# The first units of a fused attention kernel: stand-in matmuls, half loads in another order, statistics one unit later

## The chip, the cores and the metric

One Trainium2 chip, eight NeuronCores. Each core runs the same program on one tile of 128 query rows (two batches of 512 rows make eight tiles). A core's engines are TensorE (PE, matmuls; PEld is its weight load), VectorE (DVE), ScalarE (ACT), GpSimd (POOL) and SyncE (SP), which here issues all loads. The metric is device time of the slowest core in microseconds. Three runs of the kernel before took 426.22, 426.82 and 427.5 us, median 426.82.

## The reference, cut to what matters

x is (2, 512, 1024), the context (2, 1024, 1024). Four steps add to x one after another:

```python
x = x + fake_quant(layernorm(x)) @ fake_quant(ctx)              # 8-bit rounding of both sides
x = x + moe_linear(layernorm(x))                                # W_base and 8 experts of rank 16, best 2
x = x + cross_attention(layernorm(x), ctx)                      # 32 query heads, 8 key/value heads of 128
x = x + gated_bottleneck(layernorm(x))                          # 64 experts of 8 columns, best 16
```

The cross attention's keys and values are ctx @ Wk.T and ctx @ Wv.T and don't depend on x, so a core can work on them before x is there.

## The kernel before, in words

All products are in f16, each operand split into a high and a low half (high = f16(a), low = f16(a - high)); a product of 128x128 by 128x512 takes three matmuls (high-high, high-low, low-high, `PASSES`). ScalarE writes high halves, VectorE low halves.

The first 16 units are V: unit u multiplies context tile t (128 rows, transposed, 8 chunks of 128 columns) with the weight block V0 (u 0 to 7, b = 0) or V1 (u 8 to 15), 8 chunks x 3 passes = 24 matmuls a unit, into one of three banks of PSUM. A weight block comes in four pieces of 512 KB, two chunks a piece. After the V units come K and Q units, then the attention by heads. Each engine's program is an order written out by hand; waits are on semaphores that the producing instruction counts up.

The beginning, which the change touches:

- Loads (SyncE, L416 to L442): two context tiles and two weight pieces in halves of 256 KB, alternating; then the third tile and the third and fourth piece whole; the constants `qp` and the norm weights `nw` (L427, L428); context tiles 3 and 4, each after a wait until an earlier tile's buffer is free; x (L431); further tiles alternating with rows of the context for the first step.
- Splitting (ScalarE L580 to L592, VectorE L827 to L845) in the order of the loads. Behind it on VectorE stand small constants from `qp` and `nw` (L847 to L858), context tile 3, then per unit `unit(u)` (reads the bank of unit u; low half of V) and `between(u)` (other work placed there).
- Statistics of x's rows and normalising are VectorE's `between(0)`; the linear step of the 8-bit rounding is ScalarE's `between(1)` (L538), the rounding VectorE's `between(2)` (L779), the last step ScalarE's `between(2)` (L542). TensorE turns the result in `between(5)` (L1110).
- TensorE (L1231 to L1237): 20 stand-in matmuls of ones into bank 7 (`warm`, L1055), whose results nobody reads; then units 0 to 2 by weight piece: two pieces for units 0 and 1, two pieces for unit 2, then pieces 2 and 3 for all three; after that whole units. A unit u from 3 on needs the bank of unit u - 3 to be read.

`start_lo` and `start_hi` count first halves, `ct_lo`, `ct_hi`, `w_lo`, `w_hi` whole tiles and pieces.

Of the kernel before, what the change touches and what calls it, by code (L numbers as in the profile page):

```python
# [9 lines left out]
ALU = mybir.AluOpType  # L10
# [4 lines left out]
P = 128  # L15
# [43 lines left out]
UNIT_BANKS = 3  # L59
STARTS = 2  # L60
WARM_UP = 20
LAST_UNIT = {(k, b): u for u, (k, b, _) in enumerate(UNITS)}
# [92 lines left out]
def build(nc, x, ctx_kn, ctx_t, mask, quant, wblk, wra, lora_b, bias, normw, wqr, keys_t, out):  # L155
    with ExitStack() as mem:
        def sem(name):
            return mem.enter_context(nc.semaphore(name))
# [112 lines left out]
        def zt_turned(half):  # L271
            return zt_bank.rearrange("p (k n) -> p k n", k=BC)[:, half * BC // 2:(half + 1) * BC // 2, :]


        const_in, const_set, x_in, bias_in, mask_in, router_in = (
            sem(n) for n in ("const_in", "const_set", "x_in", "bias_in", "mask_in", "router_in"))
        w_in = [sem(f"w_in{r}") for r in range(RING_W)]
        w_hi, w_lo = sem("w_hi"), sem("w_lo")

        w_start, ct_start = ([[sem(f"{kind}_start{n}_{half}") for half in range(2)] for n in range(STARTS)]  # L280
                             for kind in ("w", "ct"))
        start_hi, start_lo = sem("start_hi"), sem("start_lo")
# [52 lines left out]

        def loads_before(n, ring):

            return n // ring + (n % ring >= STARTS)

# [51 lines left out]
        with nc.Block() as block:  # L391

            @block.sync
            def _(sp):
# [20 lines left out]

                for n in range(STARTS):  # L416
                    for half in range(2):
                        cols = start_columns(half)
                        sp.dma_start(ct_f[n][:, cols], ctx_t[n, :, cols]).then_inc(ct_start[n][half], 16)  # L419
                        first = n * PIECE + half * PIECE // 2  # L420
                        sp.dma_start(staged(n)[:, cols], wblk[ITEMS[0][1], :, first:first + PIECE // 2])\  # L421
                            .then_inc(w_start[n][half], 16)
# [46 lines left out]
            def _(act):  # L469
                def high(q):  # L470
                    item, c = SPLITS[q]
                    if c == 0:
                        slot_free(act, ITEMS[item][0])
                    act.wait_ge(w_in[q % RING_W], 16 * loads_before(q, RING_W))
                    if ITEMS[item][0] == "O7":
                        nc.scalar.activation(parts(q, 0), staged(q), ACT.Copy, scale=WSC,
                                             accum_out=w_sum[:, c:c + 1]).then_inc(w_hi, 1)
                    else:
                        nc.scalar.activation(parts(q, 0), staged(q), ACT.Copy, scale=WSC).then_inc(w_hi, 1)  # L479

                def ctx_high(t):
                    act.wait_ge(ct_in[t % RING_T], 16 * loads_before(t, RING_T))
                    nc.scalar.activation(ctx_tile(0, t), ct_f[t % RING_T], ACT.Copy)\
                        .then_inc(ct_hi, 1)
# [47 lines left out]
                def between(u):  # L532
# [46 lines left out]

                for n in range(STARTS):  # L580
                    for half in range(2):
                        cols = start_columns(half)
                        act.wait_ge(ct_start[n][half], 16)
                        nc.scalar.activation(ctx_tile(0, n)[:, cols], ct_f[n][:, cols], ACT.Copy)\
                            .then_inc(ct_hi if half else start_hi, 1)
                        act.wait_ge(w_start[n][half], 16)
                        nc.scalar.activation(parts(n, 0)[:, cols], staged(n)[:, cols], ACT.Copy, scale=WSC)\
                            .then_inc(w_hi if half else start_hi, 1)
                for n in range(STARTS, PIECES):
                    if n < RING_T:  # L590
                        ctx_high(n)
                    high(n)  # L592

                for t in range(RING_T, CTX_EARLY):
# [59 lines left out]
            def _(dve):  # L654
# [171 lines left out]
                link(nc.vector.memset(pick[:, :], -BIG))  # L826
                for n in range(STARTS):  # L827
                    for half in range(2):
                        cols = start_columns(half)
                        if half:  # L830
                            dve.wait_ge(ct_hi, n + 1)
                        else:
                            dve.wait_ge(start_hi, 2 * n + 1)
                        nc.vector.tensor_tensor(ctx_tile(1, n)[:, cols], ct_f[n][:, cols], ctx_tile(0, n)[:, cols],
                                                ALU.subtract).then_inc(ct_lo if half else start_lo, 1)
                        if half:
                            dve.wait_ge(w_hi, n + 1)
                        else:
                            dve.wait_ge(start_hi, 2 * n + 2)
                        nc.vector.scalar_tensor_tensor(parts(n, 1)[:, cols], staged(n)[:, cols], WSC, parts(n, 0)[:, cols],  # L840
                                                       ALU.mult, ALU.subtract).then_inc(w_lo if half else start_lo, 1)
                for n in range(STARTS, PIECES):
                    if n < RING_T:
                        ctx_low(n)
                    low(n)  # L845
# [10 lines left out]

                link(nc.vector.tensor_tensor(wqk[:, :], nw[:, 0:1], nw[:, 1:2], ALU.mult))
                link(nc.vector.tensor_scalar(wqk[:, :], wqk[:, :], float(P) ** -0.5, None, ALU.mult))  # L858

# [185 lines left out]
            def _(pe):  # L1045
# [22 lines left out]
                def turn_rows(banks, done):  # L1068
                    for c in range(2):
                        turn_half(banks, c, done)  # L1070

                def unit(u, chunks=range(KC)):
# [4 lines left out]
                    if u < STARTS and chunks[-1] < KC // 2:  # L1077
                        pe.wait_ge(start_lo, 2 * u + 1)
                    elif kind == "V" and b == 0:
                        pe.wait_ge(ct_lo, t + 1)  # L1080
# [4 lines left out]
                    for k in chunks:  # L1085
                        if u == 0 and k < 2 * STARTS and k % 2 == 0:
                            pe.wait_ge(start_lo, k + 2)
                        elif (new and k % 2 == 0) or (u == 0 and k < 2 * STARTS):
                            lo_wait(pe, FIRST[name] + k // 2)
# [126 lines left out]
                def share(g, n, heads=range(HG)):  # L1216
# [172 lines left out]
```

## Time and profile before

| | |
|---|---|
| runs | 426.22, 426.82, 427.5 us, median 426.82 |
| profiled execution | 427.26 us |
| its span, slowest core (4) | 425.5 us (cores: 423.8 to 425.5) |
| TensorE busy | 415.1 us, 98% |
| VectorE busy | 353.7 us, 83% |
| ScalarE busy | 271.3 us, 64% |
| loads and stores | 62.36 MB, mean 147 GB/s |

The span runs from the first to the last instruction of a core; the device time also holds what lies around it. Busy time is a share of the whole span. A matmul's end is modelled and matmuls overlap, so a matmul's listed duration is longer than the step from one to the next.

### The profile page before, as it was taken

The numbers are of one execution on the slowest core, as the hardware profiler recorded it, in microseconds if no ns is written. First come the engines' busy times: TensorE is split into PE (matmuls) and PEld (weight loads), VectorE is DVE, ScalarE is ACT, GpSimd is POOL, SyncE is SP. The second block draws the span as 40 slices with busy tenths as digits, with TensorE's granted clock in tenths as the row PEclk, the third lists the DMA queues.
The fourth block names the chain that finished last, engine by engine and source line by source line (L and its number), as shares of the span: only waits on it lengthen the run. The fifth ranks groups of instructions, "written<-read, shape, count | busy, mean of one in ns | idle before, by whom it ended". The sixth has DMA issues, their size and how long they took to land.

```text
span 425.5 us, 6125 instructions; the slowest of 8 cores (423.8 to 425.5 us)
## 1 busy us (share of the span) xinstructions
PE 415.1 (98%) x2187; PEld 216.6 (51%) x2187; DVE 353.7 (83%) x779; ACT 271.3 (64%) x538; POOL 1.3 (0%) x10
## 2 busy tenths in 40 slices
PE   6999999999999999999999999999999999999996
PEld 2344444454454455555545555555555555556664
DVE  1577998891599999799995988989999898989983
ACT  3546956242346654666645868889989898899530
POOL 1000000000000000000000000000000000000000
PEclk9899999999999999999999999999999999999999
DMA  7965979381726767476761330453445453546301
GB/s 140 322 231 129 349 203 293 94 201 70 173 74 172 200 173 178 120 174 189 166 181 42 99 100 5 144 135 101 145 116 154 133 157 102 151 122 171 101 2 49
DMA packets 18350, 62.36 MB, mean 147 GB/s; under 512 B 2320, under 2 KB 2704, under 8 KB 18320
## 3 DMA queue, kind: packets, MB, share of 16 engines
q1 hardware_dynamic: 18320, 61.98, 52.8%
q8 instruction: 17, 0.28, 0.3%
q14 instruction: 13, 0.11, 0.1%
HBM read 61.45 MB, written 0.52 MB: 146 GB/s over the span
## 4 chain that ended last, share of the span: by engine, by line
PE 88%; DVE 6%; DMA 3%; SPq 1%; issue 1%; ACT 0%; DVEq 0%
PE psum L1092 46%; PE psum L1051 14%; PE psum L1169 9%; PE psum L1198 7%; PE psum L1184 6%; DMA stage<-in_wblk 3%; PE psum L1103 2%; DVE w_mem L659 1%; PE psum L1211 1%; DVE c_mem L930 1%; DVE w_mem L867 1%; PE psum L1123 1%; SPq L421 1%; PE psum L1065 1%; SPq L419 1%
## 5 line engine op out<-in xcount | busy, mean ns | idle before, releaser
L1092 PE MATMUL psum<-w_mem,c_mem 128*128 128x512 f16 x768 | 171.5, 381 | 3.9 <-DVE w_mem L840 3.2
L1092 PEld LDWEIGHTS psum<-w_mem,c_mem 128*128 128x128 f16 x768 | 75.1, 98 | 93.5 <-DVE w_mem L840 4.1
L659 DVE SCALAR_TENSOR_TENSOR w_mem<-stage,w_mem 128x1024 f16<-128x1024 f32 x86 | 102.6, 1220 | 4.0 <-ACT w_mem L479 3.4
L479 ACT ACTIVATE w_mem<-stage 128x1024 f16<-128x1024 f32 x82 | 84.3, 1068 | 5.2 <-DMA stage<-in_wblk 5.2
L526 ACT ACTIVATE junk<-psum 128x128 bf16<-128x128 f32 x96 | 25.2, 280 | 51.5 <-PE psum L1092 51.5
L1169 PE MATMUL psum<-k_mem,q_mem 128*128 128x512 f16 x192 | 46.7, 379 | 0.4 <-DVE stat L867 0.4
L867 DVE CUSTOM_DVE_ANT_0 w_mem<-psum,maskt 128x1024 f32<-128x1024 f32 x32 | 39.0, 1220 | 8.6 <-issue 8.3
L620 ACT ACTIVATE c_mem<-psum 128x512 f16<-128x512 f32 x64 | 34.7, 597 | 17.8 <-PE psum L1184 17.7
L1051 PE MATMUL psum<-w_mem,h_mem 128*128 128x512 f16 x192 | 44.0, 379 | 0.7 <-DVE h_mem L885 0.7
L1092 PE MATMUL psum<-w_mem,ht 128*128 128x512 f16 x192 | 42.9, 379 | 0.0
L930 DVE TENSOR_TENSOR c_mem<-psum,c_mem 128x512 f16<-128x512 f32 x64 | 41.1, 684 | 0.6 <-ACT c_mem L620 0.6
L565 ACT ACTIVATE w_mem<-w_mem,stat 128x1024 f32<-128x1024 f32 x32 | 37.0, 1155 | 3.7 <-DVE stat L867 3.7
L1198 PE MATMUL psum<-c_mem,v_mem 128*128 128x512 f16 x168 | 38.6, 379 | 0.0
L517 ACT ACTIVATE v_mem<-psum 128x512 f16<-128x512 f32 x16 | 9.5, 592 | 38.6 <-PE psum L1092 38.6
L1184 PE MATMUL psum<-ident,w_mem 128*128 128x128 f32 x256 | 33.2, 273 | 0.0
L1184 PEld LDWEIGHTS psum<-ident,w_mem 128*128 128x128 f32 x256 | 30.0, 140 | 6.2
L1169 PEld LDWEIGHTS psum<-k_mem,q_mem 128*128 128x128 f16 x192 | 18.6, 98 | 21.7 <-DVE stat L867 0.6
L1092 PEld LDWEIGHTS psum<-w_mem,ht 128*128 128x128 f16 x192 | 18.8, 98 | 21.1
L1051 PEld LDWEIGHTS psum<-w_mem,h_mem 128*128 128x128 f16 x192 | 18.6, 98 | 20.0 <-issue 0.9
L578 ACT ACTIVATE w_mem<-w_mem,stat 128x1024 f32<-128x1024 f32 x25 | 28.8, 1152 | 0.0
L730 DVE SCALAR_TENSOR_TENSOR v_mem<-psum,v_mem 128x512 f16<-128x512 f32 x16 | 11.0, 687 | 17.2 <-ACT v_mem L517 17.2
L1198 PEld LDWEIGHTS psum<-c_mem,v_mem 128*128 128x128 f16 x168 | 16.0, 98 | 17.7 <-DVE xa L892 1.1
(165 smaller groups left out, 386.1 us busy)
## 6 DMA issues: line engine op xcount, KB each, us to landing
stage<-in_wblk SPq DMA_DIRECT2D x94, 512.0 KB, 5.3
k_mem<-in_ctx_kn SPq DMA_DIRECT2D x8, 512.0 KB, 5.7
v_mem<-in_ctx_t SPq DMA_DIRECT2D x6, 512.0 KB, 9.0
v_mem<-in_ctx_t SPq DMA_DIRECT2D x4, 256.0 KB, 8.4
stage<-in_wblk SPq DMA_DIRECT2D x4, 256.0 KB, 8.6
stage<-in_wra SPq DMA_DIRECT2D x1, 544.0 KB, 6.9
xa<-in_x SPq DMA_DIRECT2D x1, 512.0 KB, 10.8
stage<-in_lora_b SPq DMA_DIRECT2D x1, 512.0 KB, 5.9
```

Source lines behind the costliest of these rows:

```text
L479: nc.scalar.activation(parts(q, 0), staged(q), ACT.Copy, scale=WSC).then_inc(w_hi, 1)
L565: nc.scalar.activation(prob[r], prob[r], ACT.Exp, bias=stat[:, 0, r:r + 1], scale=-1.0, accum_out=stat[:, 1, r:r + 1]).then_inc(exped, 1)
L578: nc.scalar.activation(prob[r], prob[r], ACT.Copy, scale=stat[:, 2, r:r + 1]).then_inc(normed[0], 1)
L620: nc.scalar.activation(pt[g % 2][0][:, 4 * c:4 * c + 4, i * P:(i + 1) * P], turn_bank[c].rearrange("p (k n) -> p k n", k=4), ACT.Copy).the ...
L659: nc.vector.scalar_tensor_tensor(parts(q, 1), staged(q), WSC, parts(q, 0), ALU.mult, ALU.subtract)\
L867: nc.vector.tensor_tensor_reduce(out=prob[r].rearrange("p (n w) -> p n w", n=2), in0=psum[:, score_bank(t):score_bank(t) + 2, :], in1=mask ...
L930: nc.vector.tensor_tensor(part[1], turn_bank[c].rearrange("p (k n) -> p k n", k=4), part[0], ALU.subtract).then_inc(p_lo, 1)
L1051: ins = nc.tensor.matmul(dst, left[k][l], right[k][r], start=(first and k == 0 and (l, r) == PASSES[0]), stop=(last and k == n - 1 and (l, ...
L1092: ins = nc.tensor.matmul(bank[u % UNIT_BANKS], left, w[r][:, k, :], start=(k == 0 and (l, r) == PASSES[0]), stop=(k == KC - 1 and (l, r) = ...
L1169: ins = nc.tensor.matmul(bank[score_bank(t) + n], qt[l][:, t, :], kt[r][:, g, n * W512:(n + 1) * W512], start=((l, r) == PASSES[0]), stop= ...
L1184: ins = nc.tensor.transpose(turn_bank[c][:, j * P:(j + 1) * P], prob[t % RING_E][:, k * P:(k + 1) * P], ident[:, :])
L1198: ins = nc.tensor.matmul(value_bank(g), v[l][:, g // HG, k, g % HG * P:(g % HG + 1) * P], pt[g % 2][r][:, k, :], start=(k == 0 and (l, r) ...
```

## The change

`STARTS` goes from 2 to 4, `WARM_UP` from 20 to 30, and a list gives the order of all first loads, now 14 halves (three context tiles, four weight pieces), in which ScalarE and VectorE split them too. TensorE takes single chunks instead of pairs for the first four chunks, in another order, with three stand-ins behind each of the first two. `nw` is loaded later, and what is computed from it moves to `between(9)` on VectorE. The constants' load goes behind context tile 3, whose load waits for the first tile's second half. Statistics, linear step and last step of the rows move one unit later; the rounding stays in `between(2)`.

```diff
-STARTS = 2
-WARM_UP = 20
+STARTS = 4
+FIRST_HALVES = (("ct", 0, 0), ("w", 0, 0), ("ct", 1, 0), ("w", 0, 1), ("ct", 2, 0), ("w", 1, 0), ("w", 1, 1),
+                ("ct", 0, 1), ("w", 2, 0), ("w", 2, 1), ("ct", 1, 1), ("ct", 2, 1), ("w", 3, 0), ("w", 3, 1))
+WARM_UP, FILL = 30, 3
...
-                for n in range(STARTS, PIECES):
-                    if n < RING_T:
-                        load_ctx_t(n)
-                    load_w(n)
+                load_ctx_t(RING_T)
                 sp.dma_start(qp[:, :], quant).then_inc(const_in, 16)
-                sp.dma_start(nw[:, :], normw).then_inc(const_in, 16)
-                load_ctx_t(RING_T)
                 load_ctx_t(RING_T + 1)
                 sp.dma_start(xa[:, :], x).then_inc(x_in, 16)
...
                 load_w(8)
+                sp.dma_start(nw[:, :], normw).then_inc(norm_in, 16)
...
-                    if u == 1:
+                    if u == 2:
                         act.wait_ge(h_done, 1)
                         nc.scalar.activation(h[:, :], h[:, :], ACT.Relu, scale=qc[:, 0:1], bias=qp[:, 1:2])\
                             .then_inc(x_lin, 1)
-                    if u == 2:
+                    if u == 3:
                         act.wait_ge(const_set, 6)
                         act.wait_ge(x_round, 1)
...
-                    if u == 0:
+                    if u == 1:
                         dve.wait_ge(x_in, 16)
                         stats()
                         normalise()
...
+                    if u == PRODUCT - 1:
+                        dve.wait_ge(norm_in, 16)
+                        link(nc.vector.tensor_tensor(wqk[:, :], nw[:, 0:1], nw[:, 1:2], ALU.mult))
+                        link(nc.vector.tensor_scalar(wqk[:, :], wqk[:, :], float(P) ** -0.5, None, ALU.mult))
...
-                dve.wait_ge(const_in, 32)
+                dve.wait_ge(const_in, 16)
...
-                early = [(c, u) for c in range(STARTS) for u in range(STARTS)] + \
-                    [(c, u) for c in range(STARTS) for u in range(STARTS, UNIT_BANKS)]
-                for c, u in early + [(c, u) for c in range(STARTS, PIECES) for u in range(UNIT_BANKS)]:
+                early = [(c, u) for c in range(2) for u in range(2)] + [(c, 2) for c in range(2)]
+                for c, u in early + [(c, u) for c in range(2, 4) for u in range(UNIT_BANKS)]:
+                    unit(u, range(c, c + 1))
+                    if (c, u) in early[:2]:
+                        warm(bank[7], FILL)
+                for c, u in [(c, u) for c in range(2, PIECES) for u in range(UNIT_BANKS)]:
                     unit(u, range(2 * c, 2 * c + 2))
```

## Rows read from the trace of the kernel before

**Rows 1.** Chain that ended last, core 4, to 80 us: start, duration, what.

```profile
7.24 11.96 DMA stage<-in_wblk
...
45.74 25.90 PE psum L1092 x120
```

**Rows 2.** Table by stretch, core 4: duration; busy PE, PEld, DVE, ACT, POOL; clock, DMA share, GB/s.

```profile
13.00:16.00 3.00, 2.99 (x8) 1.06 (x9) 1.93 (x4) 2.19 (x3) 0.00 (x0) 0.50 0.96 211
...
45.00:72.00 27.00, 27.00 (x133) 12.51 (x132) 26.42 (x36) 17.54 (x20) 0.00 (x0) 1.00 0.92 271
...
280.00:400.00 120.00, 119.96 (x673) 68.30 (x671) 110.80 (x175) 106.38 (x160) 0.00 (x0) 1.00 0.48 137
```

**Rows 3.** Timeline of TensorE, core 4: start, duration, instruction, [idle before, releaser].

```profile
1.28 6.71 PE L1058 MATMUL psum<-ones 128*128 128x512 f16 x20 [1.28 <-POOL off L461]
10.44 0.81 PE L1092 MATMUL psum<-w_mem,c_mem 128*128 128x512 f16 x3 [2.46 <-DVE w_mem L840]
...
13.01 8.13 PE L1092 MATMUL psum<-w_mem,c_mem 128*128 128x512 f16 x30 [0.22 <-DVE c_mem L834]
21.68 23.62 PE L1092 MATMUL psum<-w_mem,c_mem 128*128 128x512 f16 x108 [0.54 <-DVE w_mem L659]
```

**Rows 4.** Timeline of TensorE, core 0.

```profile
10.31 0.81 PE L1092 MATMUL psum<-w_mem,c_mem 128*128 128x512 f16 x3 [2.75 <-DVE w_mem L840]
11.76 32.43 PE L1092 MATMUL psum<-w_mem,c_mem 128*128 128x512 f16 x141 [0.64 <-DVE w_mem L840]
```

**Rows 5.** Timeline of TensorE, core 7.

```profile
1.28 7.29 PE L1058 MATMUL psum<-ones 128*128 128x512 f16 x20 [1.28 <-POOL off L461]
9.64 0.81 PE L1092 MATMUL psum<-w_mem,c_mem 128*128 128x512 f16 x3 [1.08 <-DVE w_mem L840]
...
20.88 23.62 PE L1092 MATMUL psum<-w_mem,c_mem 128*128 128x512 f16 x108 [0.81 <-DVE w_mem L659]
```

**Rows 6.** Spans and mean granted clock of cores.

```profile
core 0: 424.7 us, clock 0.996
...
core 4: 425.5 us, clock 0.996
...
core 7: 424.6 us, clock 1.000
```

**Rows 7.** Timeline of ScalarE, core 4: its first splits.

```profile
8.94 0.63 ACT L587 ACTIVATE w_mem<-stage 128x512 f16<-128x512 f32 x1 [3.24 <-DMA stage<-in_wblk]
...
10.55 0.63 ACT L587 ACTIVATE w_mem<-stage 128x512 f16<-128x512 f32 x1 [0.38 <-DMA stage<-in_wblk]
...
13.50 0.63 ACT L587 ACTIVATE w_mem<-stage 128x512 f16<-128x512 f32 x1
...
14.84 1.06 ACT L483 ACTIVATE c_mem<-v_mem 128x1024 f16<-128x1024 f32 x1 [0.71 <-DMA v_mem<-in_ctx_t]
...
20.55 1.06 ACT L479 ACTIVATE w_mem<-stage 128x1024 f16<-128x1024 f32 x1 [0.28 <-DMA stage<-in_wblk]
```

**Rows 8.** Timeline of VectorE and ScalarE, core 4, 28 to 76 us.

```profile
28.29 1.28 DVE L686 BATCH_NORM_STATS2 st<-xa 128x6 f32<-128x512 f32 x2
...
32.08 0.81 DVE L702 TENSOR_SCALAR h<-xa,st 128x1024 f32<-128x1024 f32 x1
...
39.52 1.15 ACT L545 ACTIVATE k_mem<-h,off 128x1024 bf16<-128x1024 f32 x1 [2.79 <-DVE h L781]
...
41.28 0.69 DVE L730 SCALAR_TENSOR_TENSOR v_mem<-psum,v_mem 128x512 f16<-128x512 f32 x1 [1.85 <-ACT v_mem L517]
...
58.14 1.22 DVE L659 SCALAR_TENSOR_TENSOR w_mem<-stage,w_mem 128x1024 f16<-128x1024 f32 x1
...
75.56 1.41 DVE L791 SCALAR_TENSOR_TENSOR xa<-psum,qc,xa 128x512 f32<-128x512 f32 x2 [2.57 <-PE psum L1123]
```

**Rows 9.** DMA issues: instruction, count, KB each, median us from issue to landing.

```profile
xa<-in_x SPq DMA_DIRECT2D x1, 512.0 KB, 10.8
...
qp<-in_quant SPq DMA_DIRECT2D x1, 2.0 KB, 10.2
```

More of the change, by code:

```diff
@@ L272, in zt_turned @@
             return zt_bank.rearrange("p (k n) -> p k n", k=BC)[:, half * BC // 2:(half + 1) * BC // 2, :]
+        norm_in = sem("norm_in")
         const_in, const_set, x_in, bias_in, mask_in, router_in = (
@@ L278, in build @@
         w_hi, w_lo = sem("w_hi"), sem("w_lo")
-        w_start, ct_start = ([[sem(f"{kind}_start{n}_{half}") for half in range(2)] for n in range(STARTS)]
-                             for kind in ("w", "ct"))
+        half_in = {(kind, n, half): sem(f"{kind}_start{n}_{half}") for kind, n, half in FIRST_HALVES}
         start_hi, start_lo = sem("start_hi"), sem("start_lo")
@@ L334, in start_columns, with loads_before @@
             return slice(half * PIECE // 2, (half + 1) * PIECE // 2)
-        def loads_before(n, ring):
-            return n // ring + (n % ring >= STARTS)
+        def loads_before(n, ring, starts):
+            return n // ring + (n % ring >= starts)
         def lo_wait(eng, q):
@@ L414, in load_ctx @@
                     sp.dma_start(ctx_f[j % RING_N], ctx_kn[j, :, :]).then_inc(cn_in[j % RING_N], 16)
[L416 to L419, printed above, removed]
+                for kind, n, half in FIRST_HALVES:
+                    cols = start_columns(half)
+                    if kind == "ct":
+                        sp.dma_start(ct_f[n][:, cols], ctx_t[n, :, cols]).then_inc(half_in[kind, n, half], 16)
+                    else:
                         first = n * PIECE + half * PIECE // 2
                         sp.dma_start(staged(n)[:, cols], wblk[ITEMS[0][1], :, first:first + PIECE // 2])\
-                            .then_inc(w_start[n][half], 16)
-                for n in range(STARTS, PIECES):
-                    if n < RING_T:
-                        load_ctx_t(n)
-                    load_w(n)
+                            .then_inc(half_in[kind, n, half], 16)
+                load_ctx_t(RING_T)
                 sp.dma_start(qp[:, :], quant).then_inc(const_in, 16)
-                sp.dma_start(nw[:, :], normw).then_inc(const_in, 16)
-                load_ctx_t(RING_T)
                 load_ctx_t(RING_T + 1)
@@ L473, in high @@
                         slot_free(act, ITEMS[item][0])
-                    act.wait_ge(w_in[q % RING_W], 16 * loads_before(q, RING_W))
+                    act.wait_ge(w_in[q % RING_W], 16 * loads_before(q, RING_W, STARTS))
                     if ITEMS[item][0] == "O7":
@@ L481, in ctx_high @@
                 def ctx_high(t):
-                    act.wait_ge(ct_in[t % RING_T], 16 * loads_before(t, RING_T))
+                    act.wait_ge(ct_in[t % RING_T], 16 * loads_before(t, RING_T, RING_T))
                     nc.scalar.activation(ctx_tile(0, t), ct_f[t % RING_T], ACT.Copy)\
@@ L578, in divide @@
                     nc.scalar.activation(prob[r], prob[r], ACT.Copy, scale=stat[:, 2, r:r + 1]).then_inc(normed[0], 1)
[L580 to L583, printed above, removed]
+                for kind, n, half in FIRST_HALVES:
+                    cols = start_columns(half)
+                    act.wait_ge(half_in[kind, n, half], 16)
+                    if kind == "ct":
                         nc.scalar.activation(ctx_tile(0, n)[:, cols], ct_f[n][:, cols], ACT.Copy)\
                             .then_inc(ct_hi if half else start_hi, 1)
-                        act.wait_ge(w_start[n][half], 16)
+                    else:
                         nc.scalar.activation(parts(n, 0)[:, cols], staged(n)[:, cols], ACT.Copy, scale=WSC)\
                             .then_inc(w_hi if half else start_hi, 1)
[L589 to L592, printed above, removed]
                 for t in range(RING_T, CTX_EARLY):
@@ L826, in _ @@
                 link(nc.vector.memset(pick[:, :], -BIG))
-                for n in range(STARTS):
-                    for half in range(2):
-                        cols = start_columns(half)
+                firsts = 0
+                for kind, n, half in FIRST_HALVES:
+                    cols = start_columns(half)
+                    firsts += not half
+                    if not half:
+                        dve.wait_ge(start_hi, firsts)
+                    if kind == "ct":
                         if half:
                             dve.wait_ge(ct_hi, n + 1)
-                        else:
-                            dve.wait_ge(start_hi, 2 * n + 1)
                         nc.vector.tensor_tensor(ctx_tile(1, n)[:, cols], ct_f[n][:, cols], ctx_tile(0, n)[:, cols],
                                                 ALU.subtract).then_inc(ct_lo if half else start_lo, 1)
+                    else:
                         if half:
                             dve.wait_ge(w_hi, n + 1)
-                        else:
-                            dve.wait_ge(start_hi, 2 * n + 2)
                         nc.vector.scalar_tensor_tensor(parts(n, 1)[:, cols], staged(n)[:, cols], WSC, parts(n, 0)[:, cols],
                                                        ALU.mult, ALU.subtract).then_inc(w_lo if half else start_lo, 1)
[L842 to L845, printed above, removed]
-                dve.wait_ge(const_in, 32)
+                dve.wait_ge(const_in, 16)
                 nc.vector.reciprocal(qc[:, 0:1], qp[:, 0:1]).then_inc(qc_done, 1)
@@ L1070, in turn_rows, with first_half @@
                         turn_half(banks, c, done)
+                def first_half(kind, n):
+                    return [x[:2] for x in FIRST_HALVES if not x[2]].index((kind, n)) + 1
                 def unit(u, chunks=range(KC)):
@@ L1076, in unit @@
                     new = u == 0 or (kind, b) not in [x[:2] for x in UNITS[:u]]
-                    if u < STARTS and chunks[-1] < KC // 2:
-                        pe.wait_ge(start_lo, 2 * u + 1)
+                    if u < UNIT_BANKS and chunks[-1] < KC // 2:
+                        pe.wait_ge(start_lo, first_half("ct", u))
                     elif kind == "V" and b == 0:
@@ L1086, in unit @@
                         if u == 0 and k < 2 * STARTS and k % 2 == 0:
-                            pe.wait_ge(start_lo, k + 2)
+                            pe.wait_ge(start_lo, first_half("w", k // 2))
                         elif (new and k % 2 == 0) or (u == 0 and k < 2 * STARTS):
```

2 lines of the change are left out of this document (removed).

## The prediction, made before the result was known

> **What bounds the kernel now.** I read the chain of waits first, then TensorE's timeline on single cores, then the table by stretch, then the timelines of ScalarE, VectorE and the queue of loads.
>
> The chain [rows 1] starts on SyncE, goes over a weight transfer that ends at 19.20 us, and from there is TensorE: 120 matmuls of units 6 to 10 take 25.90 us, 0.2158 us each, with nothing between. The table by stretch [rows 2] says that this goes on: TensorE is busy 27.00 of 27.00 us from 45 to 72 and 119.96 of 120.00 from 280 to 400. So behind the first units the program lasts as long as TensorE's work, and only the time of getting into that stretch can move. I call t72 the moment at which the first three V units (72 matmuls) are issued. On core 4 it is 21.68 + 36 x 0.2158 = 29.45 [rows 3]. On core 0, 11.76 + 32.43 = 44.19 is the end of unit 5; less 72 x 0.2158 and the 0.31 us by which core 4's row overhangs, t72 is 28.34 [rows 4]. On core 7 it is 20.88 + 7.77 = 28.65 [rows 5]. With the spans [rows 6], what remains after t72 is 396.0 us on core 4 (span 425.5), 396.4 on core 0, 396.0 on core 7: the remainder hardly differs, so a core's span is t72 + 396.0 to 396.4.
>
> How t72 comes about on core 4 [rows 3]: stand-ins until 7.99; idle 2.46 us; first real matmul at 10.44; another gap; 30 matmuls in 8.13 us, which is more than 30 x 0.2158 = 6.5; a wait of 0.54 us for the third weight piece; then full speed. The 8.13 has its reason in the clock: from 13 to 16 us the granted clock is 0.50 [rows 2], the 1.2 GHz level, after the idle of 2.46 us and the smaller gaps behind it. Core 7, whose gaps are split differently, kept the full clock (1.000 in [rows 6], 0.996 elsewhere) and has a t72 only 0.8 us earlier.
>
> **The change part by part, core 4.**
>
> Warm-up of 30 instead of 20: ten more at 0.2158 = 2.16 us, so stand-ins last until 7.99 + 2.16 = 10.15. The first real matmul needs the first context half and the first weight half, which keep places one and two in the queue: ScalarE gets that weight half at 8.94 [rows 7], matmul at 10.44. The 10.15 lies in front of that: cost nothing, gap 0.3 us instead of 2.46. Where the cover is gone: on core 7, whose 20 end at 1.28 + 7.29 = 8.57 because more of them run slow [rows 5], 30 end at about 10.6, against a real start at 10.44 or earlier on other cores; there the warm-up sets the start.
>
> Fill: two times three stand-ins, 6 x 0.2158 = 1.3 us, all on the path if data is ready. It is: the third half now is the second tile's, its VectorE part done by about 11.0, and the fourth (ScalarE 10.55, [rows 7]) by 11.9. I count the full 1.3.
>
> Order of the loads: seven halves feed 36 matmuls (four weight chunks for three tiles) instead of eight for 36; what matters is the ninth to fourteenth. Places by the old landings: fourth 10.55, eighth by 13.50, ninth and tenth (then one whole tile) 14.84, third weight piece 19.20 [rows 1], last 20.55 [rows 7]. With no gap the matmuls need the ninth half (first of the third weight piece) split at 10.44 + 42 x 0.2158 = 19.5, and the last at about 24.0. The ninth now follows the eighth at 13.5 at once, half as large as the piece that took from 14.8 to 19.2. Bounds for its landing: 14.3 (0.8 later, the step of the fourth to eighth half, 2.95 us for four) and 17.9 (as long as the whole piece, 4.4). Splitting costs ScalarE 0.63, VectorE 0.69 and a short queue, 1.4 together. So it is ready between 15.7 and 19.3. I take 18.5, nearest to the slow piece; no gap. The last, at 20.55 or 0.7 later for three more issues, is ready by 22.6, against 24.0. Between zero and 0.5 us of waiting; I take 0.2.
>
> Against cutting the loads small speaks the Trainium skill, page "DMA: Bandwidth & Descriptors", section "Anatomy of one DMA — SWDGE (gpsimd) path": some 2.0 us fixed and then bytes over 436 GB/s for each, a fit for the other issue path. An estimate by it: 2.6 us for a half, 3.2 for a whole, so three whole loads in halves would cost 6.0 us more if run one after another, and the last weight would come after 26. The halves in this trace landed 0.74 us apart (places four to eight), so the fixed part overlaps here.
>
> Sum on core 4: t72 = 10.44 + 78 x 0.2158 = 27.27, against 29.45. No half clock is in it, as no gap over 0.5 us is left. Core 0: 10.31 + 16.83 = 27.14 against 28.34 [rows 4]. Core 7: 10.6 + 16.83 = 27.4 against 28.65. With the remainders: 423.3, 423.5, 423.4. The slowest falls from 425.5 to 423.5, so 1.9; single cores gain 1.2 to 2.2, and which one is slowest changes from run to run. I take 1.6 after the 0.2 of waiting.
>
> Statistics a unit later: unit 1's lower half no longer stands behind them on VectorE, and ScalarE reads unit 3 ahead of its wait for the rounded rows, not behind it. In the profile that wait idled ScalarE 2.79 us up to 39.52, and VectorE 1.85 up to 41.28 for unit 3 [rows 8]. New order, worked forward: unit 1's lower half ends at about 28.3, statistics and normalising take 28.29 to 32.89 as before, two tiles, one context row and the rounding end at 38.1, unit 3's lower half at 38.8 instead of 41.97. Three us earlier, with TensorE two earlier. The linear step of the rows is then done by 39.5; TensorE asks for it at t72 + 15.7 = 43. Nothing on the path.
>
> That lead is needed: VectorE is busy 26.42 of 27.00 us from 45 to 72 [rows 2], and the last piece of the second V weight, split at 58.14 to 59.36 [rows 8], is wanted by unit 8 at 45.58 + 48 x 0.2158 + 18 x 0.2158 = 59.8: 0.46 us to spare. Two us earlier, it must be earlier too; by the lead above it ends at 56.2, wanted at 57.6.
>
> The queue of loads: the fourth tile, the constants, the fifth tile and x now stand behind waits for second halves (about 15 and 20 us), where x was issued before 15. Landing took 10.8 us for x and 10.2 for the constants [rows 9], behind several other transfers. Constants: issue 15.2, landing between 17 and 25.4. VectorE's constants, the fourth tile and unit 0's lower half queue behind that wait, and unit 3 on TensorE behind them; at 25.4 unit 3 waits 0.7, at 22 nothing. x: issue 20.3, landing 24 to 31.1. Up to 28.3 it costs nothing; at 31.1 the lead of VectorE shrinks by 2.8 and unit 8 waits 1.2 us. I take nothing for both, since the transfers in front have shrunk by then.
>
> Norm weights: one issue and two small VectorE instructions move to unit 9; VectorE idles 2.57 us soon behind [rows 8]. Nothing, and without that idle two of its smallest instructions.
>
> Against the runs: the profiled execution took 427.26 us for its span of 425.5; the median shown is 426.82, 0.44 less. 426.82 - 1.6 = 425.2.
>
> **Rivals.**
>
> *TensorE starves at the third weight piece.* If its first half lands as late as the whole piece did, 19.2, and not half-way, the fifth chunk waits until 20.6: 1.1 us. Of the gain 0.5 to 0.8 is left: 426.2. For it: the two long pauses of the old queue, up to 8.94 and 14.84 to 19.20, are both at a weight load. Against it: half the bytes, and an earlier place. Beyond 2 us of waiting the clock falls as in [rows 2], eight matmuls at twice the time, 1.7 us more; then t72 is 27.3 + 2.2 + 1.7 = 31.2 on core 4 and the program is slower, 428.5. It decides where that half lands after about 20.
>
> *The gain is given back at unit 8.* If x lands at 31 or VectorE's lead does not come, unit 8 waits for its last weight piece, and what remains is the 0.46 us of slack, or 1.6 - 1.2: 426.4. For it: 26.42 of 27.00 busy. Against it: the idle times of 2.79 and 1.85 us are there to be saved.
>
> *It doesn't do what it says*: the clock falls all the same, in the short gaps that are left: eight matmuls, 1.7 us, so t72 is 29.0: 426.8. Against it: core 7 with a gap of 1.08 us and two smaller ones kept the full clock [rows 5, 6].
>
> **How the numbers follow.** Forecast 0.64 (425.2, own range 424.2 to 426.0); starving a little 0.12 (426.2), starving with the clock lost 0.07 (428.5), given back at unit 8 0.10 (426.4), clock falls anyway 0.07 (426.8). The range 424.0 to 427.0 leaves out the 428.5 and the tails. About 0.3%, 1.28 us, is what a measurement of this kernel can tell from no change. Faster by more, below 425.5: nine tenths of the forecast's 0.64, so 0.57. Within: the rest of it and the three small cases, 0.33. Slower: the starved one and tails, 0.10.
>
> **What would show it.** Right: stand-ins end within 0.7 us of the first real matmul on each core, the granted clock shows no 0.50 from 10 to 30 us, t72 at 27 to 27.6, remainder still about 396. Wrong: a gap before the fifth weight chunk; an idle TensorE at unit 3 (constants), 6 or 8 (VectorE); a remainder above 396.5, which would mean that the gain was given back behind the front.

## The result

The changed kernel takes 425.42 us (median of 7 runs, 425.18 to 425.63) against 426.82 of the kernel before in the same measurement; the ratio is 0.9964, with an interval of 0.9949 to 0.998. So 1.4 us, where 1.6 were forecast. Its profiled execution took 425.63 us, with spans of 422.2 to 423.9 us. In some executions, more of them in the later measurements, some cores had a lower clock over about a third of a span that was then 28 us or more longer; the times below are of the executions without, and such cores are left out.

TensorE's timeline on the slowest core, now core 3, and on core 0 answers to [rows 3] and [rows 4] (start, duration, instruction, idle before and releaser):

```profile
1.28 9.02 PE L1052 MATMUL psum<-ones 128*128 128x512 f16 x30 [1.28 <-POOL off L462]
10.46 0.81 PE L1090 MATMUL psum<-w_mem,c_mem 128*128 128x512 f16 x3 [0.17 <-DVE w_mem L841]
11.11 0.81 PE L1052 MATMUL psum<-ones 128*128 128x512 f16 x3
12.24 0.82 PE L1090 MATMUL psum<-w_mem,c_mem 128*128 128x512 f16 x3 [0.32 <-DVE c_mem L836]
12.89 0.81 PE L1052 MATMUL psum<-ones 128*128 128x512 f16 x3
13.54 29.95 PE L1090 MATMUL psum<-w_mem,c_mem 128*128 128x512 f16 x138
```

```profile
10.39 0.81 PE L1090 MATMUL psum<-w_mem,c_mem 128*128 128x512 f16 x3
...
12.98 29.95 PE L1090 MATMUL psum<-w_mem,c_mem 128*128 128x512 f16 x138
```

The last row of each has no idle time ahead of it and runs through units 0 to 5: 138 matmuls in 29.95 us, where core 4 before took its last 138 in two pieces, the first of them partly at half clock, with a wait of 0.54 us between [rows 3]. 66 of the 138 belong to the first three units, so t72 is 13.54 + 66 x 0.2158 = 27.78 on core 3 and 27.22 on core 0. On core 0 the first real matmul stands right behind the last stand-in; on core 3 it waits 0.17 us for data, and the second group 0.32. The waits differ by core; the longest ahead of the first real matmul is core 2's, 1.17 us:

```profile
1.28 8.09 PE L1052 MATMUL psum<-ones 128*128 128x512 f16 x30 [1.28 <-POOL off L462]
10.54 0.81 PE L1090 MATMUL psum<-w_mem,c_mem 128*128 128x512 f16 x3 [1.17 <-DVE w_mem L841]
```

The table by stretch of core 3 and the spans answer to [rows 2] and [rows 6] (duration; busy PE, PEld, DVE, ACT, POOL; clock, DMA share, GB/s):

```profile
13.00:16.00 3.00, 3.00 (x16) 1.35 (x14) 2.52 (x4) 1.79 (x3) 0.00 (x0) 1.00 1.00 223
...
45.00:72.00 27.00, 27.00 (x127) 12.25 (x125) 24.08 (x34) 16.14 (x19) 0.00 (x0) 1.00 0.89 252
...
280.00:400.00 120.00, 119.96 (x672) 68.13 (x671) 111.43 (x176) 106.11 (x161) 0.00 (x0) 1.00 0.53 136
```

```profile
core 0: 423.2 us, clock 1.000
...
core 3: 423.9 us, clock 1.000
```

From 13 to 16 us the clock is 1.00 and 16 matmuls fit where it was 0.50 and 8 before. The remainder after t72 is 423.9 - 27.8 = 396.1 on core 3 and 396.0 on core 0, and lies between 395.8 and 396.3 on all eight, as before: everything that was gained was gained ahead of t72. VectorE, busy 26.42 us of 27 from 45 to 72 before, now has 24.08.

The chain of waits, which led over the third weight piece up to 19.20 us [rows 1], now passes to TensorE at 12.24 us, from the third half load:

```profile
1.63 9.17 DMA v_mem<-in_ctx_t
...
12.24 0.82 PE psum L1090 x3
...
13.71 29.78 PE psum L1090 x138
```

### The profile page after: what moved, and what is told of

Its sections match the earlier page's. It is cut to its first block, busy times and chain, and to the rows that moved or that the text cites. A ratio compares the mean times of both kernels' runs of the same rounds, so it can differ in the third digit from the quotient of the medians.

```text
span 423.9 us, 6169 instructions; the slowest of 8 cores (422.2 to 423.9 us)
## 1 busy us (share of the span) xinstructions
PE 416.7 (98%) x2203; PEld 218.1 (51%) x2203; DVE 354.2 (84%) x782; ACT 272.1 (64%) x541; POOL 1.3 (0%) x10
## 4 chain that ended last, share of the span: by engine, by line
PE 90%; DVE 5%; DMA 2%; issue 1%; ACT 0%; SPq 0%; DVEq 0%
PE psum L1090 48%; PE psum L1045 14%; PE psum L1167 9%; PE psum L1196 8%; PE psum L1182 6%; PE psum L1101 2%; DMA v_mem<-in_ctx_t 2%; PE psum L1209 1%; DVE w_mem L655 1%; DVE c_mem L924 1%; DVE w_mem L861 1%; PE psum L1121 1%; PE psum L1059 1%; PE psum L1290 0%; PE psum L1283 0%
## 5 line engine op out<-in xcount | busy, mean ns | idle before, releaser
L1090 PE MATMUL psum<-w_mem,c_mem 128*128 128x512 f16 x768 | 169.7, 379 | 0.5 <-DVE c_mem L836 0.3
L655 DVE SCALAR_TENSOR_TENSOR w_mem<-stage,w_mem 128x1024 f16<-128x1024 f32 x84 | 100.1, 1219 | 0.7 <-ACT w_mem L477 0.2
L480 ACT ACTIVATE w_mem<-stage 128x1024 f16<-128x1024 f32 x80 | 82.2, 1068 | 0.7 <-DMA stage<-in_wblk 0.7
```

Of the source, the lines that this page charges most:

```text
L655: nc.vector.scalar_tensor_tensor(parts(q, 1), staged(q), WSC, parts(q, 0), ALU.mult, ALU.subtract)\
L1090: ins = nc.tensor.matmul(bank[u % UNIT_BANKS], left, w[r][:, k, :], start=(k == 0 and (l, r) == PASSES[0]), stop=(k == KC - 1 and (l, r) = ...
```

## The experiments

The theory: t72 is what moves, and three things make it: stand-ins that close the gap ahead of the first real matmul and so hold the clock; an order of loads in which the next half is there when TensorE comes to it; and room on VectorE for a TensorE that comes earlier. Rivals: only the stand-ins count, or only the order, or the move of the statistics is idle. Three parts of the change were not varied by themselves: the size of the first loads, the order of the matmuls, and the later places of constants and norm weights. Many of the differences below are no wider than the intervals; there the traces say more than the times.

### The stand-ins alone, and the change without them

Stand-ins alone, the kernel before with

```diff
-WARM_UP = 20
+WARM_UP = 30
```

> The kernel before with 30 stand-ins instead of 20 and nothing else. Theory A: the clock stays at 1.00 and the gap ahead of the first real matmul closes, but TensorE then waits for the third weight piece, which is split at about 20 to 21.5 us whatever it does before: t72 is that plus 7.8 us, 27.8 to 29.4, so 426.0 to 426.5 us, and the wait ahead of the third piece is 1 to 3 us where the kernel before had 0 to 0.8. Theory C (the clock is the whole gain): 425.4 us. Theory B (the order is the whole gain): 426.8 us.

Measured: 426.25 us against 426.94 of the kernel before beside it, ratio 0.9993 with an interval of 0.9981 to 1.0006. TensorE's timeline on its slowest core:

```profile
1.28 8.22 PE L1058 MATMUL psum<-ones 128*128 128x512 f16 x30 [1.28 <-POOL off L461]
9.33 0.81 PE L1092 MATMUL psum<-w_mem,c_mem 128*128 128x512 f16 x3
11.00 0.82 PE L1092 MATMUL psum<-w_mem,c_mem 128*128 128x512 f16 x3 [0.85 <-DVE w_mem L840]
13.11 4.09 PE L1092 MATMUL psum<-w_mem,c_mem 128*128 128x512 f16 x18 [1.29 <-DVE c_mem L834]
18.60 26.22 PE L1092 MATMUL psum<-w_mem,c_mem 128*128 128x512 f16 x120 [1.40 <-DVE c_mem L664]
```

18 matmuls take 4.09 us, so the clock is full; none of the 92 core spans of this kernel shows a lower one. But TensorE now stands waiting for data, 0.85, 1.29 and 1.40 us: what the clock gives, the old order of loads takes. The time is where theory A had it, 426.0 to 426.5: half of the gain by the medians, 0.3 us by the ratio, and the interval includes no gain at all. Where the wait lies differs from what I expected: on this core it is the third context tile (L664) that TensorE waits 1.40 us for, and the third weight piece is waited for on cores 0, 3 and 5, by 0.64 to 0.87 us, not 1 to 3. In the kernel before, core 4 shows why stand-ins give so little alone: its third weight piece was split at 20.31 + 1.23 = 21.54 us and TensorE came for it too early even at half clock [rows 3], so there the half clock itself cost nothing.

The change without stand-ins between and with the old number ahead:

```diff
-WARM_UP, FILL = 30, 3
+WARM_UP, FILL = 20, 0
```

> The changed kernel with 20 stand-ins ahead and none between the first real matmuls, all else kept. Theory A (the stand-ins hold the clock and the new order of loads feeds TensorE): idle of about 2.5 us ahead of the first real matmul, granted clock 0.50 for about 3.4 us, eight matmuls at twice the time cost 1.7 us, the fill's 0.65 to 1.3 us comes back, so the moment t72 (72 matmuls issued) is 0.5 to 1 us later than in the changed kernel: 426.1 us. Theory B (the order of loads does it all, stand-ins are only cost): 424.5 to 424.8 us. Theory C (stand-ins do it all): t72 as in the kernel before, 426.8 us.

Measured: 427.33 us, where 426.1 was expected, but from a single execution, so the time is weak evidence; the cores tell more, 16 of 32 core spans have a mean clock of 0.992 to 0.996, which marks a stretch at half clock. Core 0 and core 1 of the profiled execution:

```profile
9.34 0.81 PE L1090 MATMUL psum<-w_mem,c_mem 128*128 128x512 f16 x3 [1.78 <-DVE w_mem L841]
10.33 0.82 PE L1090 MATMUL psum<-w_mem,c_mem 128*128 128x512 f16 x3 [0.19 <-DVE c_mem L836]
11.57 29.95 PE L1090 MATMUL psum<-w_mem,c_mem 128*128 128x512 f16 x138 [0.41 <-DVE w_mem L841]
```

```profile
10.41 0.81 PE L1090 MATMUL psum<-w_mem,c_mem 128*128 128x512 f16 x3 [2.89 <-DVE w_mem L841]
11.93 32.16 PE L1090 MATMUL psum<-w_mem,c_mem 128*128 128x512 f16 x141 [0.71 <-DVE c_mem L836]
```

Core 0 keeps its clock and has a span of 421.6 us, shorter than any core of the changed kernel. On core 1, after an idle of 2.89 us, 141 matmuls take 32.16 us instead of 30.6, its granted clock from 12 to 15 us is 0.50, and its span is 424.2. The metric is the slowest core, so a loss that falls on some cores is paid nearly every time. Here stand-ins ahead are an insurance. That the lucky core is faster isn't shown to come from the ten stand-ins left out ahead: the fill is gone too, and with 30 ahead and no fill, below, a core also has 421.6 us.

### Stand-ins between, and a smaller number ahead

Fill away, 30 ahead kept, measured with the changed kernel beside it:

```diff
-WARM_UP, FILL = 30, 3
+WARM_UP, FILL = 30, 0
```

> The changed kernel once more, beside the three that follow. All theories: 425.4 us, t72 between 26.2 and 27.8 us on the eight cores, no granted clock of 0.50 from 10 to 30 us.

> The changed kernel without the three stand-ins behind each of the first two groups of real matmuls (30 ahead kept). Theory A (TensorE sets the start from the first real matmul on, and the fill stands on its path): the third half's and fourth half's data come at about 11.5 and 12.3 us, so of the 1.3 us of fill 0.65 comes back and the rest turns into short waits: t72 0.65 us earlier, 424.8 us. Rival F (the fill is what holds the clock over the short gaps): 0.50 shows in the granted clock on some cores, 1.7 us more there, 426.5 us.

Measured: the changed kernel again 425.57, ratio 0.9968 (0.9956 to 0.998); without the fill 424.82, ratio 0.9958 (0.9943 to 0.9972). 0.75 us less by the medians, 0.4 by the ratios, whose intervals overlap. The trace agrees: t72 lies between 25.8 and 27.3 us on its eight cores, 26.2 to 27.7 on those of the changed kernel beside it. Its slowest core:

```profile
1.28 9.26 PE L1052 MATMUL psum<-ones 128*128 128x512 f16 x30 [1.28 <-POOL off L462]
10.54 0.81 PE L1090 MATMUL psum<-w_mem,c_mem 128*128 128x512 f16 x3
11.68 0.82 PE L1090 MATMUL psum<-w_mem,c_mem 128*128 128x512 f16 x3 [0.34 <-DVE c_mem L836]
13.01 29.95 PE L1090 MATMUL psum<-w_mem,c_mem 128*128 128x512 f16 x138 [0.51 <-DVE w_mem L841]
```

The fill's 1.3 us become waits of 0.34 and 0.51 us, and the clock stays at 1.00 on every core. So the fill wasn't needed beside 30 stand-ins ahead; rival F falls. On this core, the slowest, nearly all of the fill's time comes back as waiting: t72 is 27.25 - 10.54 = 16.71 us behind the first real matmul, where 72 steps without a wait are 15.54. On core 6 it is 15.54.

Fewer ahead, no fill:

```diff
-WARM_UP, FILL = 30, 3
+WARM_UP, FILL = 26, 0
```

> The changed kernel with 26 stand-ins ahead and no fill. On four of eight cores of the changed kernel the first real matmul stood right behind the last stand-in, with its data 0.1 to 0.5 us older. Theory A: those cores start 0.1 to 0.4 us earlier than without the fill alone, the others not, so the slowest core hardly moves: 424.7 us. Rival F (the longer gap ahead of the first real matmul, up to 2 us, costs the clock): 426.5 us and 0.50 on some cores, as with 20 stand-ins.

Measured: 425.96 us, ratio 0.9983 (0.9971 to 0.9995), slower than with 30 by 1.1 us, against my expectation (424.7) and in the direction of rival F (426.5); the two intervals just touch. 13 of 86 core spans show the lower mean clock, none of 44 with 30. Core 6 in the profiled execution, with its timeline and then the clock by stretch (duration, PE busy, clock, DMA share, GB/s):

```profile
1.28 7.45 PE L1052 MATMUL psum<-ones 128*128 128x512 f16 x26 [1.28 <-POOL off L462]
9.64 0.81 PE L1090 MATMUL psum<-w_mem,c_mem 128*128 128x512 f16 x3 [0.91 <-DVE w_mem L841]
11.85 32.11 PE L1090 MATMUL psum<-w_mem,c_mem 128*128 128x512 f16 x141 [1.40 <-DVE c_mem L836]
```

```profile
10.00:12.00 2.00, 0.60 (x4) 0.88 1.05 406
12.00:15.00 3.00, 3.00 (x8) 0.51 1.00 204
15.00:18.00 3.00, 3.00 (x16) 1.00 1.00 345
```

The clock fell here behind idles of 0.91 and 1.40 us, and eight matmuls ran where sixteen could. Core 2 of the same execution kept it behind 1.02 and 1.09 us. Four stand-ins, 0.86 us, are the difference between an insured start and one that isn't.

### The order of the loads

The changed kernel with its halves in the old order:

```diff
-FIRST_HALVES = (("ct", 0, 0), ("w", 0, 0), ("ct", 1, 0), ("w", 0, 1), ("ct", 2, 0), ("w", 1, 0), ("w", 1, 1),
-                ("ct", 0, 1), ("w", 2, 0), ("w", 2, 1), ("ct", 1, 1), ("ct", 2, 1), ("w", 3, 0), ("w", 3, 1))
+FIRST_HALVES = (("ct", 0, 0), ("w", 0, 0), ("ct", 0, 1), ("w", 0, 1), ("ct", 1, 0), ("w", 1, 0), ("ct", 1, 1),
+                ("w", 1, 1), ("ct", 2, 0), ("ct", 2, 1), ("w", 2, 0), ("w", 2, 1), ("w", 3, 0), ("w", 3, 1))
```

> The changed kernel with its 14 halves in the old order (both halves of a tile alternating with both halves of a weight piece, the third tile ninth and tenth), the order of the matmuls kept. Theory A: the second tile's first half now comes fifth (wait of about 1 us behind the first three matmuls), the third tile's ninth (ready at 15 to 18 us, wanted at 14.4: wait 1 to 3 us), the clock falls on some cores: 427.5 us. Theory C (only the stand-ins matter): 425.4 us.

Measured: 426.45 us, ratio 0.999 (0.9973 to 1.0007). So the order is worth about 0.9 us of the 1.4, by the medians and by the ratios, and the rival that only stand-ins matter is unlikely: the intervals of the two ratios overlap by little (that of the changed kernel ends at 0.998), and the median core span is 424.0 us, against 423.2 in the changed kernel. But I had expected 427.5. Its slowest core shows why less:

```profile
9.86 0.81 PE L1090 MATMUL psum<-w_mem,c_mem 128*128 128x512 f16 x3
...
12.47 0.82 PE L1090 MATMUL psum<-w_mem,c_mem 128*128 128x512 f16 x3 [1.15 <-DVE c_mem L836]
...
13.77 30.24 PE L1090 MATMUL psum<-w_mem,c_mem 128*128 128x512 f16 x138
```

The wait for the second tile's first half is there, 1.15 us. The wait for the third tile, of which I had expected 1 to 3 us, isn't: 138 matmuls take 30.24 us, 0.3 more than without any wait. And the clock held, on all of 78 core spans.

Weight half ahead of the first context half, with 26 stand-ins and no fill:

```diff
-WARM_UP, FILL = 30, 3
+WARM_UP, FILL = 26, 0
-FIRST_HALVES = (("ct", 0, 0), ("w", 0, 0), ("ct", 1, 0), ("w", 0, 1),
+FIRST_HALVES = (("w", 0, 0), ("ct", 0, 0), ("ct", 1, 0), ("w", 0, 1),
```

> As the one with 26 stand-ins and no fill, with the first weight half issued ahead of the first context half. Theory A (the start hangs on the first weight half's landing, 7.9 to 9.2 us, which is a matter of its place in the queue): it lands earlier, by 2 us or more, the first context half is then the later one, at 5 to 7 us, and with the real start at 8.5 to 9 us the span falls by about 1 us more: 423.9 us. Rival H (a first weight half is slow in itself, wherever it stands): it lands at 7.5 to 9 us as before, 424.7 us.

Measured: 424.70 us, ratio 0.9956 (0.9939 to 0.9973); 5 of 62 core spans with the lower mean clock. ScalarE's timeline on core 4:

```profile
6.42 0.63 ACT L588 ACTIVATE w_mem<-stage 128x512 f16<-128x512 f32 x1 [4.41 <-DMA stage<-in_wblk]
9.03 0.63 ACT L585 ACTIVATE c_mem<-v_mem 128x512 f16<-128x512 f32 x1 [1.98 <-DMA v_mem<-in_ctx_t]
```

The weight half is there at 6.42, where in second place it came at 8.94 [rows 7]; but now the context half, in second place, is late, at 9.03. Over the eight cores the first weight half is ready at 3.8 to 7.7 us and the context half at 6.9 to 9.2, so the second place in the queue is late whichever of the two stands there, and rival H falls on all cores but one (7.68 us, where it had 7.5 to 9). The pair is complete at 8.05 us on average, with the context half first, 26 stand-ins and no fill at 8.04: a matmul needs both, so no earlier start came of it. The time is still 1.3 us under that version's 425.96. Fewer of its core spans lost the clock, 5 of 62 against 13 of 86, which two such counts don't tell apart; its median core span is 422.3 us against 422.5.

The same order with 30 stand-ins:

```diff
-WARM_UP, FILL = 30, 3
+WARM_UP, FILL = 30, 0
-FIRST_HALVES = (("ct", 0, 0), ("w", 0, 0), ("ct", 1, 0), ("w", 0, 1),
+FIRST_HALVES = (("w", 0, 0), ("ct", 0, 0), ("ct", 1, 0), ("w", 0, 1),
```

> The changed kernel with the first weight half issued ahead of the first context half, 30 stand-ins, no fill: the two edits that each gave something, without the 26 that cost the clock on some cores. Theory A: the pair of first halves is complete 0.2 to 0.5 us earlier than with the context half first, but 30 stand-ins end at 9.4 to 10.6 us and set the start on most cores, no 0.50 on any core: 424.7 us, 2 us under the kernel before and within 0.2 of the version with only the fill taken out. Rival (the order of the first two halves still moves the slowest core): 424.3 us.

Measured: 425.2 and 424.64 us, two executions, ratio 0.9949 (0.9925 to 0.9973). None of 36 core spans lost the clock. It can't be told from the version with only the fill taken out (0.9943 to 0.9972): both have medians under the changed kernel's, and the order of the first two halves is left open.

### The statistics

Back in their old place in the changed kernel (ScalarE's two steps likewise one unit earlier):

```diff
-                    if u == 1:
+                    if u == 0:
                         dve.wait_ge(x_in, 16)
                         stats()
                         normalise()
```

> The changed kernel with statistics, linear step and last step of the rows back in their old units. Theory A (the move is needed because VectorE has no slack there): unit 1's lower half comes behind x's landing, statistics and a tile, at 33 to 34.7 us, where unit 4 wants its bank at about 32.6, so TensorE waits 0.3 to 2.3 us at unit 4 on the cores whose x lands late, 426.3 us. Rival (the move is idle, the lead of TensorE passes anyway): 425.4 us, no wait at unit 4.

Measured: six executions between 425.67 and 428.18 us, median 425.86, ratio 0.9982 (0.9963 to 1.0002). Core 4 of the profiled execution (that of 428.18) shows what the move is for; VectorE and TensorE, then the clock by stretch:

```profile
27.51 1.29 DVE L682 BATCH_NORM_STATS2 st<-xa 128x6 f32<-128x512 f32 x2 [2.01 <-DMA xa<-in_x]
...
33.18 0.68 DVE L726 SCALAR_TENSOR_TENSOR v_mem<-psum,v_mem 128x512 f16<-128x512 f32 x1
```

```profile
34.01 12.21 PE L1090 MATMUL psum<-w_mem,c_mem 128*128 128x512 f16 x48 [2.10 <-DVE v_mem L726]
```

```profile
35.00:39.00 4.00, 4.00 (x13) 0.57 0.84 203
```

VectorE stands 2.01 us for x, then does the statistics, and unit 1's lower half is done at 33.86; TensorE has waited 2.10 us for that bank at unit 4, and loses the clock on top: 13 matmuls in 4 us. Its remainder after t72 is 399.8 instead of 396.0. On cores 0 and 2 of the same execution VectorE stood 1.29 and 0.41 us for x, and TensorE waited 1.37 and 0.49 us at unit 4, at full clock; on the other cores it waited 0.2 us or nothing. Core 0:

```profile
33.70 6.63 PE L1090 MATMUL psum<-w_mem,c_mem 128*128 128x512 f16 x30 [1.37 <-DVE v_mem L726]
```

In the kernel before, unit 1's lower half ended at 34.62 and unit 4 came for it at 29.45 + 24 x 0.2158 = 34.63. So there was no time to spare, and the move is needed on the cores whose x lands late, once TensorE comes earlier. Without it the median is 0.3 us above the changed kernel's 425.57 (0.6 by the ratios), which the overlapping intervals don't show to be real, and the worst execution 2.6 us, where I had expected 0.9; one of 84 core spans lost the clock, this one.

Alone, the kernel before with the same three pieces one unit later:

```diff
-                    if u == 0:
+                    if u == 1:
                         dve.wait_ge(x_in, 16)
                         stats()
                         normalise()
```

> The kernel before with only the statistics, linear step and last step of the rows one unit later. Theory A (the move makes room for a TensorE that comes earlier and is worth nothing alone: unit 4's bank was free just in time): same as before, 426.8 us, remainder after t72 still 396 us, unit 1's lower half some 5 us earlier. Rival (the move by itself saves a wait): 0.5 us or more under the kernel before.

Measured: 426.85 and 425.73 us, two executions, the kernel before beside them 426.5 to 427.8. That is inconclusive on the time. The trace has remainders of 395.8 to 396.3 us, as before (396.0 to 396.4), and its slowest core, 5, still waits 1.62 us for the third tile. Unit 1's lower half ends there at 30.27 us, 4.4 us earlier than the 34.62 above, where some 5 was expected. So nothing in it shows a gain of its own, and none is excluded.

## Why the prediction was right

The sum: right in its form. It put t72 at the first real matmul plus 78 steps, 16.83 us. On seven of eight cores it is 16.8 to 17.0 us behind it. For cores 4, 0 and 7 spans of 423.3, 423.5 and 423.4 us were forecast, and 423.2, 423.2 and 423.1 came.

Warm-up: right in what it did, not in the exact times. 30 stand-ins ended at 10.30 on core 3 and 10.55 on core 0, in the forecast range of 10.15 to 10.6, but at 9.37 on core 2 and from 9.66 to 10.29 on the other five. The gap ahead of the first real matmul shrank from 2.46 us [rows 3] to 0 on four cores and 0.17 to 1.17 on the others. Two signs that were named for being right failed by this: the gap is over 0.7 us on cores 2 (1.17) and 5 (0.83), and t72 lies between 26.3 and 27.8, not 27 and 27.6. The other two held: the clock is 1.00 from 10 to 30 us on every core, and the remainder is about 396.

Fill: right as a term, since its six stand-ins do stand on the path of the changed kernel; the reason given for it, that data is ready, is half right. The third half was taken to be ready at 11.0. On core 3 it was ready at 12.18, so TensorE waited 0.32 us even behind the fill. Taking the fill out saved 0.75 us by the medians, not 1.3: roughly half of it covers waits that are there without it.

Loads: right that TensorE doesn't starve; the value chosen between the bounds was the slow end. ScalarE's timeline on core 3, where the ninth half was the latest of the eight cores, answers to [rows 7]:

```profile
8.96 0.63 ACT L588 ACTIVATE w_mem<-stage 128x512 f16<-128x512 f32 x1 [3.48 <-DMA stage<-in_wblk]
...
14.22 0.63 ACT L585 ACTIVATE c_mem<-v_mem 128x512 f16<-128x512 f32 x1
16.78 0.63 ACT L588 ACTIVATE w_mem<-stage 128x512 f16<-128x512 f32 x1 [1.93 <-DMA stage<-in_wblk]
18.09 0.63 ACT L588 ACTIVATE w_mem<-stage 128x512 f16<-128x512 f32 x1 [0.69 <-DMA stage<-in_wblk]
...
20.07 1.28 ACT L588 ACTIVATE w_mem<-stage 128x512 f16<-128x512 f32 x2
```

The ninth half comes at 16.78 and is split by 18.13 (18.5 taken, 15.7 to 19.3 the bounds), wanted at 13.54 + 30 x 0.2158 = 20.0. No wait, where 0.2 was allowed. On the other cores ScalarE took it up at 13.6 to 16.1 us. The last five halves stand 0.65 us apart, but ScalarE had no idle time between the last four: that is its own pace, and they came at least as fast. The prediction's 0.74 us was read from ScalarE's starts too. Its count of seven halves in place of eight for 36 matmuls is a slip: in the old order eight halves feed 24, and 36 need the third tile too. The Trainium skill's fixed cost of some 2.0 us for each transfer ("DMA: Bandwidth & Descriptors", section "Anatomy of one DMA — SWDGE (gpsimd) path") is not to be seen as a cost in a row of them on SyncE's queue. The prediction's estimate by it, for loads one after another, had the last weight come after 26 us; VectorE split it from 20.74 on.

Statistics: right in the mechanism. VectorE's and ScalarE's timelines on core 3 answer to [rows 8]:

```profile
28.71 1.27 DVE L682 BATCH_NORM_STATS2 st<-xa 128x6 f32<-128x512 f32 x2
...
38.03 0.68 DVE L726 SCALAR_TENSOR_TENSOR v_mem<-psum,v_mem 128x512 f16<-128x512 f32 x1
...
54.55 1.22 DVE L655 SCALAR_TENSOR_TENSOR w_mem<-stage,w_mem 128x1024 f16<-128x1024 f32 x1
```

```profile
38.27 1.14 ACT L546 ACTIVATE k_mem<-h,off 128x1024 bf16<-128x1024 f32 x1
```

Unit 3's lower half ends at 38.7 (38.8 forecast; 41.97 before), the rows' last step (the prediction calls it the linear one) ends at 39.5 as forecast, and TensorE comes for it at 43.3, and the last piece of the second V weight is split by 55.8, wanted at 43.77 + 66 x 0.2158 = 58.0: 2.2 us to spare instead of 0.46. What the prediction underrated is the alternative: it named unit 8 as the place where the gain could be lost, and the experiment lost it at unit 4.

Constants and x: right that they cost nothing. The issues answer to [rows 9]; the time from issue to landing fell for both:

```profile
xa<-in_x SPq DMA_DIRECT2D x1, 512.0 KB, 5.8
...
qp<-in_quant SPq DMA_DIRECT2D x1, 2.0 KB, 6.2
```

Both are issued later than before, so x didn't land earlier: at about 20.5 + 5.8 = 26.3 us on core 3 and 28.2 on core 2, against 25.5 on core 4 before. That is just inside the 28.3 up to which the prediction had it cost nothing.

Rivals: TensorE did not starve at the third weight piece, the gain was not given back at unit 8, and the clock did not fall. The last two were near: the half clock came back with 26 stand-ins, and part of the gain was given back with the statistics in their old place. Two conditions that the prediction set for the clock don't hold as rules. Gaps of over 0.5 us were left, on cores 2 and 5, and the clock held. And a wait beyond 2 us lowers it in one place and not in another: 2.10 us at unit 4 did, 2.01 to 2.16 us ahead of the first real matmul, with 20 stand-ins on cores 3, 4 and 5, didn't. Two prices of rivals are slips of the sum: a t72 of 29.0 us is 0.45 under the 29.45 of core 4 before, so 426.4 and not 426.8, and with x 2.8 us late unit 8 would wait 56.2 + 2.8 - 57.6 = 1.4 us, not 1.2.

That 1.6 us was forecast and 1.4 measured is closer than the reasons for the 1.6. The sum gave 1.9; the 0.2 us of waiting was put at the ninth half, where nothing waits, and no row is given for the rest of the step down. What came instead was the third half, which made TensorE start its second group at 12.24 instead of 11.76 on core 3, 0.48 us later, and that core was the slowest. That the one nearly made up for the other is luck.

## What to carry to other kernels

Where a kernel is bound by one engine from early on, its time is the moment at which that engine gets into its stride plus a constant: measure both on every core, and judge a change at the start by that moment on the slowest core. Feed that engine in the order in which it consumes; then close the gap ahead of the first real step with work that nobody needs, and try how much of it is enough, since too little is paid by a few cores and the metric takes the worst. When an engine is made to come earlier, look at what its next waits had to spare: unit 4 had nothing on the core that was looked at.

## What the runs showed of the hardware

The half clock, 1.2 GHz, isn't a matter of one gap's length, nor of the gaps' sum. In one execution with 20 stand-ins and no fill it came on core 2 after idles of 0.97 and 0.91 us and on core 1 after 2.89 and 0.71, and not on core 3 after 2.16 and 0.29, on core 4 after 2.01 and 0.88, nor on core 5 after 2.14 and 0.63. With 26 it came on core 6 after 0.91 and 1.40 and not on core 2 after 1.02 and 1.09. In the middle of dense work it came after 2.10 us and not after 1.37 (statistics back, cores 4 and 0). In the other versions with 30 stand-ins ahead none of 388 core spans shows it, with waits of up to 1.40 us behind them. What decides is open. Where it came it cost about 1.7 us, eight matmuls' worth: with the statistics back, 48 matmuls took 12.21 us on core 4 and 10.52 on core 0, which kept the clock. On core 4 of the kernel before a wait for data hid it.

The second load at the start is late whichever tensor it is. The second 256 KB half was ready 2.7 to 5.4 us after the first on the cores of the changed kernel, where it is weight (4.86 and 8.96 us on core 3), and 1.5 to 3.6 us after it where it is context (6.42 and 9.03, weight first, core 4). Another pause of 1.1 to 1.9 us lay at the ninth half of the changed kernel on six cores (14.22 to 16.78 on core 3) and at the tenth on cores 1 and 6. Why, the runs don't tell.
